# Top-32 attention on one core: the kept weights as a difference of two exponentials, and the reciprocal moved to the end of a pair

**Profiler page.** One profiled execution on the slowest core, in us unless ns is written; L12 is line 12 of the kernel. 1 busy time (PEld: TensorE's weight loads), 2 busy tenths in 40 slices (PEclk: granted clock), 3 DMA queues, 4 the chain that ended last, 5 costly groups with the idle time before them and its releaser, 6 DMA issues. The chain is left out here.

```text
span 794.5 us, 19683 instructions
## 1 busy us (share of the span) xinstructions
PE 588.1 (74%) x5479; PEld 458.2 (58%) x5480; DVE 494.4 (62%) x2593; ACT 322.5 (41%) x1236; POOL 199.0 (25%) x344
## 2 busy tenths in 40 slices
PE   4547777777777777777269798898989898870597
PEld 1236666666666666665155566666666666560496
DVE  3685555555555555554508687979797979953242
ACT  4212222222222222223434555746656555450263
POOL 2290000000000000000010635434553636344243
PEclk9555555555555555555765788868877788595699
DMA  4280000000000000000030101101010100001231
GB/s 140 77 289 0 0 0 0 0 0 0 0 0 0 0 0 0 0 0 1 6 101 1 54 15 42 54 2 54 1 54 1 54 2 0 1 1 59 76 88 50
DMA packets 13360, 24.29 MB, mean 31 GB/s; under 512 B 2118, under 2 KB 7366, under 8 KB 13180
## 3 DMA queue, kind: packets, MB, share of 16 engines
q1 hardware_dynamic: 11980, 20.96, 8.2%
q0 software_dynamic: 1184, 2.83, 1.0%
q10 hardware_dynamic: 144, 0.00, 0.0%
HBM read 18.46 MB, written 5.32 MB: 30 GB/s over the span
## 5 line engine op out<-in xcount | busy, mean ns | idle before, releaser
L467 PE MATMUL bank<-h_hi,wh 128*128 128x8 f16 x2304 | 115.4, 169 | 90.9 <-DVE h_hi L424 90.9
L467 PEld LDWEIGHTS bank<-h_hi,wh 128*128 128x128 bf16 x2304 | 91.3, 105 | 110.9 <-DVE h_hi L424 110.9
L455 PE MATMUL bank<-xn_in,wi 128*128 (+1 forms) x392 | 120.5, 401 | 3.5 <-PEq L147 3.5
L438 ACT ACTIVATE sig<-bank 128x24 f32<-128x24 f32 x192 | 36.9, 192 | 166.8 <-PE bank L467 166.8
L455 PEld LDWEIGHTS bank<-xn_in,wi 128*128 128x128 f32 x392 | 98.6, 311 | 5.1 <-issue 5.0
L1138 DVE MATCH_REPLACE8 rest<-m,rest 128x192 f32<-128x192 f32 x288 | 95.6, 341 | 0.0
L416 DVE SCALAR_TENSOR_TENSOR cell<-sig 128x8 f32<-128x8 f32 x192 | 34.7, 181 | 85.9 <-ACT sig L438 85.9
L1133 DVE MAX8 m<-rest 128x8 f32<-128x192 f32 x288 | 83.5, 344 | 0.0
L540 POOL MEMSET ones<- 8x128 f32 x1 | 0.2, 194 | 308.6 <-POOLq L362 308.6
L444 ACT ACTIVATE tanh_c<-cell 128x8 f32<-128x8 f32 x192 | 40.2, 209 | 73.3 <-DVE cell L420 73.3
L424 DVE TENSOR_TENSOR h_hi<-sig_o,tanh_c 128x8 f16<-128x8 f32 x192 | 36.3, 189 | 52.9 <-ACT tanh_c L444 52.9
(11 more groups left out here) (231 smaller groups left out, 1126.4 us busy)
## 6 DMA issues: line engine op xcount, KB each, us to landing
ew<-expert SPq DMA_DIRECT2D x16, 258.0 KB, 2.7
xw<-expert SPq DMA_DIRECT2D x1, 4112.0 KB, 14.9
ew<-expert SPq DMA_DIRECT2D x16, 256.5 KB, 3.3
scr_x<-blank SPq DMA_DIRECT2D x1, 2441.5 KB, 20.4
xs<-scr_x SPq DMA_DIRECT2D x19, 128.5 KB, 2.1
tw<-tokw SPq DMA_DIRECT2D x1, 512.0 KB, 3.4
x_sb<-xT SPq DMA_DIRECT2D x1, 512.0 KB, 4.5
h_in<-txtT SPq DMA_DIRECT2D x1, 512.0 KB, 6.8
```

Of the source, the lines that this page charges most:

```text
L438: act.activation(sig[:, :, :, 1], ifg_ps[k][:, 0:3 * GB].rearrange("p (g s b) -> p g s b", g=3, s=G)[:, :, q, :], ACT.Sigmoid).then_inc(s_ ...
L455: pe.matmul(o, wi[:, j * P:(j + 1) * P], xn_in[:, cols], start=(j in (0, 3)), stop=False, skip_group_check=True)
L467: return pe.matmul(gate_out(j, k, q * B, (q + 1) * B), wh[w][:, j * P:(j + 1) * P], h[:, :], start=False, stop=False, skip_group_check=True)
```

**Timings so far.**

- time, median of 3 runs: 797.23 us (795.71 to 798.06)
- span of the profiled execution: 794.5 us
- mean granted TensorE clock over the span: 0.659
- TensorE busy: 588.1 us (74%)
- VectorE busy: 494.4 us (62%)
- ScalarE busy: 322.5 us (41%)
- GpSimd busy: 199.0 us (25%)

**Task.**

```python
NUM_HEADS = 8
TOP_K = 32
...
S = jnp.einsum('bhqd,bhkd->bhqk', Q, K) / jnp.sqrt(jnp.float32(hd))
A = jax.nn.softmax(S, axis=-1)
vals, idx = jax.lax.top_k(A, TOP_K)
...
tkA = jnp.zeros_like(A).at[bi, hi, qi, idx].set(vals)
Hd = jnp.einsum('bhqk,bhkd->bhqd', tkA, V)
values = Hd.transpose(0, 2, 1, 3).reshape(B, N, E)
return values @ W_o.T
```

**Patch.** VectorE's masks go. ScalarE takes a second exponential, of `rest`, with the same scale and bias (`exr`): where an element was replaced by -3e38 it is zero, elsewhere it is the same value as in `ex`, so `ex - exr` holds the kept exponentials and zeros. GpSimd takes that difference and multiplies it with the reciprocal, for all three tiles, where it had one mask and three products. VectorE's reciprocal is now behind the pair's own four rounds, no longer ahead of the third round of the next pair. On ScalarE the new exponentials of a pair stand directly ahead of the exponentials of the next pair, those of an image's last pair behind the first score copy of the next image, and those of the very last pair ahead of the squares and copies that belong to the stage after.

```diff
--- before.py
+++ after.py
@@ -702,8 +702,6 @@
             NP = HEADS // 2
             NT = 3
             QR = T - P
-            p_keep = asem("p_keep")
-            ND = 2
             OPS = 24
             ew = ab("ew", [P, KSEL, XW])
             hid = ab("hid", [P, KSEL, NJ, T])
@@ -727,7 +725,7 @@
             ex = ab("ex", [P, NP, NT, T])
             zsum = ab("zsum", [P, NP, NT])
             rz = ab("rz", [P, NP, NT])
-            keep = ab("keep", [P, NP, NT, T])
+            exr = ab("exr", [P, NP, NT, T])
             prob = ab("prob", [P, NP, NT, T])
             pt = ab("pt", [KC, NT, 2, P])
             hid_ps = [bank[0], bank[1]]
@@ -742,7 +740,7 @@
             (c_gelu, c_eo, c_sq, c_ln, c_rstd, c_q, c_k, c_v, c_sa, c_sb, c_e, c_tpa, c_tpb, c_o, c_pr) = (
                 asem(n) for n in ("gelu", "eo", "square", "ln", "rstd", "q", "k", "v", "copied01", "copied2", "exp",
                                   "ptcopy01", "ptcopy2", "ocopy", "product"))
-            (d_top, d_rz, d_keep) = (asem(n) for n in ("top", "rz", "keep"))
+            d_top, d_rz, c_r, p_diff = (asem(n) for n in ("top", "rz", "exprest", "difference"))
             (p_nb, p_prob, p_xn, p_h3, p_g, p_weo, p_h2) = (asem(n) for n in (
                 "nbias", "prob", "xn", "h3", "gcol", "weighted", "h2"))
 
@@ -1033,6 +1031,13 @@
                                            bias=nbias[:, p, i:i + 1], accum_out=zsum[:, p, i:i + 1])\
                                .then_inc(c_e, 1)
 
+                    def rest_exps(b, p):
+                        n = 4 * b + p
+                        for i in range(NT):
+                            act.wait_ge(d_top, OPS * n + 21 + i + 1)
+                            act.activation(exr[:, p, i, :], rest[:, p, i, :], ACT.Exp, scale=SCALE,
+                                           bias=nbias[:, p, i:i + 1]).then_inc(c_r, 1)
+
                     def copy_turned(b, p):
                         n = 4 * b + p
                         wait(act, s_av, n)
@@ -1062,6 +1067,8 @@
 
                     def body(b, prev, nxt):
                         copy_scores(b, 2)
+                        if prev:
+                            rest_exps(b - 1, 3)
                         exps(b, 0)
                         if nxt:
                             hidden(b + 1, 0)
@@ -1075,6 +1082,7 @@
                             copy_turned(b - 1, 3)
                         if nxt:
                             output(b + 1, 1)
+                        rest_exps(b, 0)
                         exps(b, 1)
                         if prev:
                             copy_sums(b - 1)
@@ -1086,6 +1094,7 @@
                         copy_turned(b, 0)
                         if nxt:
                             inverse_root(b + 1)
+                        rest_exps(b, 1)
                         exps(b, 2)
                         if nxt:
                             copy_qk(b + 1)
@@ -1093,6 +1102,7 @@
                         if nxt:
                             copy_scores(b + 1, 0)
                             copy_scores(b + 1, 1)
+                        rest_exps(b, 2)
                         exps(b, 3)
 
                     act.preload_act_table_set("gelu_and_others")
@@ -1106,6 +1116,7 @@
                     copy_scores(0, 0)
                     copy_scores(0, 1)
                     iterations(act, body)
+                    rest_exps(B - 1, 3)
                     act_squares(act, 0, EARLY)
                     act_copy_turned(act, 0, 8)
                     copy_turned(B - 1, 2)
@@ -1117,13 +1128,11 @@
 
                 @block.vector
                 def _(dve):
-                    def top(b, p, between=None):
+                    def top(b, p):
 
                         n, r = 4 * b + p, p
                         step = OPS * n
                         for rnd in range(TOPK // 8):
-                            if rnd == 2 and between:
-                                between()
                             for i in range(NT):
                                 if rnd:
                                     wait_alone(dve, d_top, step + 6 * rnd - 3 + i + 1)
@@ -1138,56 +1147,39 @@
                                 dve.match_replace(rest[:, r, i, :], m8[:, r, i, rnd, :],
                                                   (rest if rnd else s_sb)[:, r, i, :], NEG).then_inc(d_top, 1)
 
-                    def mask(b, p, nd=ND):
-
-                        n = 4 * b + p
                         dve.wait_ge(c_e, 3 * n + 3)
-                        dve.reciprocal(rz[:, p, :], zsum[:, p, :]).then_inc(d_rz, 1)
-                        for i in range(nd):
-
-                            dve.wait_ge(d_rz, n + 1)
-                            dve.wait_ge(d_top, OPS * n + 21 + i + 1)
-                            dve.tensor_scalar(keep[:, p, i, :], rest[:, p, i, :], NEG, rz[:, p, i:i + 1],
-                                              ALU.is_equal, ALU.mult).then_inc(d_keep, 1)
+                        dve.reciprocal(rz[:, r, :], zsum[:, r, :]).then_inc(d_rz, 1)
 
                     def body(b, prev, nxt):
-
-                        top(b, 0, (lambda: mask(b - 1, 3)) if prev else None)
-                        top(b, 1, lambda: mask(b, 0))
-                        top(b, 2, lambda: mask(b, 1))
-                        top(b, 3, lambda: mask(b, 2))
+                        for p in range(NP):
+                            top(b, p)
 
                     dve.wait_ge(s_cwr, 1)
                     dve.tensor_copy(cw[:, P:CW], out_ps[:, 0:NE]).then_inc(s_cw, 1)
                     iterations(dve, body)
-                    mask(B - 1, 3, NT)
 
                 @block.gpsimd
                 def _(pool):
                     def bias(b, p):
                         n, r = 4 * b + p, p
                         for i in range(NT):
-                            wait(pool, c_e, 3 * (n - NP) + i + 1)
+                            wait(pool, c_r, 3 * (n - NP) + i + 1)
                             wait_alone(pool, d_top, OPS * n + i + 1)
                             pool.tensor_scalar(nbias[:, r, i:i + 1], m8[:, r, i, 0, 0:1], -SCALE, None, ALU.mult)\
                                 .then_inc(p_nb, 1)
 
-                    def kept(b, p, parts=range(NT), nd=ND):
+                    def kept(b, p):
                         n, r = 4 * b + p, p
-                        for i in parts:
-                            if i >= nd:
-
-                                wait_alone(pool, d_top, OPS * n + 21 + i + 1)
-                                wait_alone(pool, d_rz, n + 1)
-                                pool.tensor_scalar(keep[:, r, i, :], rest[:, r, i, :], NEG, rz[:, r, i:i + 1],
-                                                   ALU.is_equal, ALU.mult).then_inc(p_keep, 1)
+                        for i in range(NT):
                             if p < NP - 1:
                                 wait(pool, s_tpb, n - NP + 1)
-                            if i < nd:
-                                pool.wait_ge(d_keep, ND * n + i + 1)
-                            else:
-                                wait_alone(pool, p_keep, (NT - ND) * n + i - ND + 1)
-                            pool.tensor_tensor(prob[:, r, i, :], keep[:, r, i, :], ex[:, r, i, :], ALU.mult)\
+                            wait_alone(pool, c_r, 3 * n + i + 1)
+                            pool.tensor_tensor(prob[:, r, i, :], ex[:, r, i, :], exr[:, r, i, :], ALU.subtract)\
+                                .then_inc(p_diff, 1)
+                            wait(pool, d_rz, n + 1)
+                            wait_alone(pool, p_diff, 3 * n + i + 1)
+                            pool.tensor_tensor(prob[:, r, i, :], prob[:, r, i, :],
+                                               rz[:, r, i:i + 1].to_broadcast([P, T]), ALU.mult)\
                                 .then_inc(p_prob, 1)
 
                     def combine(b, k):
@@ -1223,10 +1215,9 @@
                         bias(b, 1)
                         if nxt:
                             combine(b + 1, 0)
-                        kept(b, 0, (0, 1))
                         if nxt:
                             combine(b + 1, 1)
-                        kept(b, 0, (2,))
+                        kept(b, 0)
                         bias(b, 2)
                         if nxt:
                             norm(b + 1)
@@ -1242,7 +1233,7 @@
                     combine(0, 1)
                     norm(0)
                     iterations(pool, body)
-                    kept(B - 1, 3, nd=NT)
+                    kept(B - 1, 3)
                     residual(B - 1)
```

**Effect.** New time over old: 1.0408, so slower.

The changed kernel takes 829.92 us (median of 4 runs, 827.93 to 832.08), against 797.64 us before (795.71 to 800.11). The ratio is 1.0408, with a 95% interval of 1.0374 to 1.0442: 4.1% slower, 32 us. Some executions of a kernel fall in a slower state: medians here are of all its runs and ratios of the fast ones alone, and the medians 812.44 and 847.26 us further on each hold one slow run (fast runs: 808.41, 808.41, 816.47; and 839.83, 843.90, 850.61).

The account below looks back on a forecast made before the run. The prediction took the exchange of TensorE and ScalarE to set the loop's period, with VectorE following at little slack. Sum: 797.2 + 7.7 (seven images) - 3 (last image) + 5 (tail) = 807 us, range 792 to 816.

Parts of the forecast that it names:

- The pace: Attention loop: TensorE's exchange with ScalarE sets the period; 23.6 us less VectorE work over 32 pairs would count only if VectorE did.
- The sign read from the profile: Attention loop before the change: VectorE waited 11.1 us for ScalarE's exponentials, TensorE's transposes 0.0 us for prob.
- The exponentials on ScalarE: Between pair 0's second GELU and pair 1's exponentials, ahead of the ot copy: 1.1 us per image, 7.7 us over seven.
- room for six passes: Attention loop, GpSimd: six passes instead of three and a mask, said to fit, with no cost in the sum.
- The reciprocal's place: VectorE's reciprocal, two rounds earlier: waits for exponentials, costing much of what the masks give back; no term in the sum.
- The last image: Last image, no next one prepared: VectorE sets the pace, so 4 x 0.74 = 3 us won.
- The tail: End of attention: last pair's rest exponentials push squares and copy behind VectorE's last round, some 5 us lost.

**Why the prediction had the direction right and the size wrong.**

The main cause: the masks that the change takes from VectorE were worth 0.1%, and what takes their place costs 4.2%. GpSimd's six passes per pair cost 1.8%, ScalarE's exponentials 1.7%, and the reciprocal at the end of the pair 0.7%. Steps from the kernel before to the changed one, each against the kernel before; the last two columns are TensorE's busy and idle time (us) from the first centering to the end of the attention, in one profile each:

| kernel | us | ratio (95%) | busy | idle |
|---|---|---|---|---|
| before with no mask at all | 794.56 | 0.9987 (0.9952 to 1.0022) | 264.2 | 38.9 |
| + GpSimd's six passes in their new place | 807.61 | 1.0165 (1.0116 to 1.0215) | 272.5 | 39.1 |
| + ScalarE's exponentials of the rest | 821.97 | 1.0336 (1.0286 to 1.0385) | 275.3 | 49.8 |
| + reciprocal at the end of the pair: the changed kernel | 829.92 | 1.0408 (1.0374 to 1.0442) | 280.9 | 54.8 |

The kernel before had medians from 795.07 to 797.64 us in the series that these come from, so the steps are taken from the ratios. The last is the least certain of them, as the two intervals overlap a little; by itself, in the kernel before, the place cost 2.0% (ratio 1.0203, 1.0114 to 1.0292). In another order the parts weigh otherwise, since a delay can hide behind another: without the exponentials the early reciprocal costs 1.4% (821.91 us with it, 807.61 without), and with the early reciprocal in place the exponentials cost 0.9% (829.92 against 821.91 us). GpSimd's passes were measured in one order only.

**The pace.** The prediction held that TensorE with ScalarE sets the loop's period, so that 23.6 us less of VectorE work bring nothing there. Right in what it says of VectorE: with the masks gone and nothing in their place the kernel took 794.56 us, ratio 0.9987. The sign read from the profile was good: VectorE, 87% busy in the last six full images, still waited for exponentials, and TensorE's transposes waited 0.0 us for prob.

**The exponentials on ScalarE.** Put at 1.1 us per image on the path, 7.7 us over seven images, and at 5 us behind the loop: 12.7 us. Three of them took 1.14 us in the trace, so the price was right, though one has 443 ns and not the 363 it was worked out from. TensorE's wait for the `ot` copy did grow from 0.8 to 1.8 us per image, and without the new exponentials it was 0.8 us again. The whole step was 1.7%, 13 us; in the profiles the seven images took 10.3 us more (254.4 to 264.7) and the rest of the attention 3.2 us (57.2 to 60.3). This step was right in its mechanism and near in its size, though with the reciprocal early the exponentials cost only 0.9%, some 8 us, and two executions of the same loop can differ by 6 us, so the split is rough.

**GpSimd.** Here the prediction said that there was room for six passes, and priced them at nothing. That step failed: they cost 1.8%, 13 us (807.61 against 794.56 us). That an engine has room, 25% busy over the span, does not say that more work on it is free. What they cost is not a wait of TensorE for their results: with these passes alone it waited 0.6 us for prob between 460 and 680 us, in three waits, and its idle time over the attention was 39.1 us against 38.9 without masks. The same matmuls took 8.2 us longer, at a lower granted clock, and from the last centering to the end of the attention the mean clock was 0.70 against 0.77. Why the passes bring a lower clock stays open, and so does whether the second pass costs or its place behind both expert additions. In the changed kernel TensorE waited for prob twice in that stretch, 1.4 us in all; this is the longer wait (timelines of TensorE and GpSimd):

```profile
569.46 0.59 POOL L1177 TENSOR_TENSOR prob<-ex,exr 128x192 f32<-128x192 f32 x1
570.18 0.51 POOL L1181 TENSOR_TENSOR prob<-prob,rz 128x192 f32<-128x192 f32 x1
...
570.74 0.42 PE L873 MATMUL bank<-cst,prob 128*96 128x128 f32 x2 [0.76 <-POOL prob L1181]
```

A tile is two passes one behind the other, 0.59 and 0.51 us, and 1.19 us from tile to tile, where one product of 0.59 us stood behind VectorE's mask. The Trainium skill, GPSIMD Engine Reference, section 3.1 Elementwise, has a two-input pass at about 2.6 cycles per element; an estimate from its figures is 0.42 us for 192 elements (at 1.2 GHz) ahead of the fixed costs. This trace has 0.59 us for the whole pass.

**The reciprocal's place.** The prediction saw that VectorE would wait where it used not to, and let that eat the saved masks; it gave it no term in the sum. That step failed as well: 0.7% behind the other parts, some 6 us, and 2.0% alone. The wait goes round the loop. Changed kernel, timelines of VectorE, GpSimd and ScalarE, at the border of two images:

```profile
540.45 0.18 DVE L1151 RECIPROCAL rz<-zsum 128x3 f32<-128x3 f32 x1 [4.15 <-ACT ex L1030]
543.61 0.88 DVE L1142 MAX8 m<-s_sb 128x8 f32<-128x192 f32 x3 [2.99 <-issue]
...
544.13 0.72 POOL L1168 TENSOR_SCALAR nbias<-m 128x1 f32<-128x1 f32 x3 [1.98 <-DVE m L1142]
...
544.45 0.45 ACT L1030 ACTIVATE ex<-s_sb,nbias 128x192 f32<-128x192 f32 x1 [2.41 <-POOL nbias L1168]
```

ScalarE finishes the last pair's exponentials late; VectorE, held 4.15 us at the reciprocal and 2.99 us at the loop's border (that idle time is in the kernel before too, up to 2.5 us), begins the next image late; its maximum makes the bias, and ScalarE waits 2.41 us for that bias ahead of the GELUs that TensorE needs next. With only the reciprocal moved, TensorE waited 5.2 us for these between 460 and 680 us, and in the kernel before not at all. ScalarE's own wait for the bias in that stretch was 9.4 us in the changed kernel, 8.7 without its new exponentials and 16.4 with only the reciprocal moved; the changed kernel with only the reciprocal put back late has 2.2 us, and the kernel before and the one with GpSimd's passes alone have none in the list of that stretch. VectorE's idle time is no measure of the loss: 44.2 us with the reciprocal put back late against 46.8 us with it early, in the same stretch.

**The last image.** The prediction had 3 us won there. VectorE's pairs did come 7.1 us apart where they had been 7.7, but the part from the last centering to VectorE's last round took 48.7 us against 45.8. With the masks gone and nothing in their place it took 43.4 us, 2.4 us less; the tail then took 9.2 us against 7.3, and 0.4 us were left. So VectorE does not set the pace to the end, and this term failed too.

**The tail.** Put at 5 us, measured 4.5 us (7.3 to 11.8). The size is right, the account only in part, so some of this is luck. The squares and the copy ran behind the last pair's exponentials: the copy that stood at 704.74 us, ahead of VectorE's last reciprocal at 705.72, came at 735.81, behind one at 732.08. But with the exponentials left out the tail still took 9.6 us, so they make 2.2 of the 4.5 us. To move those exponentials behind the copies is no cure: in the kernel with the late reciprocal it lengthened the tail from 14.3 to 18.3 us.

**The clock.** The prediction left TensorE's clock out. Over the last six full images the same matmuls took 14.6 us more of TensorE's time (209.2 against 194.6), and its idle time grew by 11.0 us: more than half of the loop's loss is of a kind for which the sum had no term. The granted clock lies at its lower level, 1.2 GHz, for more of each image, and the two levels made images of 34.4 and 37.4 us even in the kernel before. Why it is at the lower level more of the time stays open. Small matmuls in four of TensorE's waits raised the mean clock of the last five images from 0.77 to 0.82 or from 0.85 to 0.90 in the kernel before and lowered it from 0.76 to 0.70 in the second, with no gain (803.47 us, 1.1% slower), and in the changed kernel it went down to between 0.70 and 0.73 (847.26 us). The Trainium skill, TensorE: Matmul & The Clock Gate, section What's actually happening, says that "activity releases the throttle". Five images of the kernel before agree; in its second image and in the changed kernel the added activity did not release it, and there the measurement decides.

The predicted 807 us are almost the time of the kernel with GpSimd's passes alone, by chance. Its range ended at 816 us, too low: GpSimd's passes and the reciprocal's place, both priced at nothing, come to some 20 us by the steps above, and the 3 us won in the last image did not come.

**What to carry to other kernels.**

An engine that is nearly full and yet waits, now and then, for another one may be a follower: take all of its extra work away first, as an experiment, before paying for it elsewhere; here that showed 0.1%. When work moves to an engine with a low busy share, measure the passes by themselves: here they cost 1.8% though TensorE hardly waited for them, so compare the busy time of the same matmuls too, and not the waits alone. And when a wait moves ahead, follow what the waiting engine does next: if that feeds the engine it waited for, the delay goes round the loop.

**What the runs showed of the hardware.**

- The same 172 matmuls of a loop image take from 30.5 to 37.3 us of TensorE's time, at mean granted clocks from 0.85 to 0.73. Two executions of the same loop body, in kernels that differ only behind the loop, gave 264.7 and 271.2 us for seven images, with 1.8 us more of busy and 4.7 us more of idle time of TensorE. Steps of 3 us in a period can come with the clock, at the same idle time of TensorE.
- Moved work can show as longer matmuls and not as a longer wait: with six passes per pair on GpSimd TensorE's idle time over the attention stayed at 39 us, and the busy time of the same matmuls rose from 264.2 to 272.5 us. Why is open.
- The granted clock can fall where matmuls are added into waits: 29 of them per image, each of 128 columns, made the changed kernel 1.8% slower, some 15 us, at mean clocks of 0.70 to 0.73 from the third image on where it had 0.73 to 0.79, in one profile each.
- GpSimd's product with a broadcast second operand (128x192 with a 128x1 column) took 506 ns against 590 ns for the difference of two full tiles.
- An exponential without the row sum takes as long as one with it by its own duration, 443 against 441 ns, but three follow each other closer: one every 0.35 us (1.14 us for the three), against one every 0.44 us.
